# Moving the second half's layernorm statistics and two bias adds in a fused cross-attention and mixture-of-experts kernel

## The edit

VectorE's sixteen-tile statistics of x: of the last eight tiles (batches 4 to 7), six are now summed in batch 0 behind part 1 and two at part 3 of batch 0; none is left in batch 1. GpSimd's `rsqrt(2)` moves from batch 1 behind part 2 to batch 2 behind part 0, VectorE's `off_mean(2)` from batch 1, part 3, to batch 2, part 2, and ScalarE waits for it in `norm(4)` and no longer ahead of batch 2. In batches 4 and 6 GpSimd's `bias_add(b + 1)` moves from ahead of `lower(b, 3)` to behind it and `keys(b + 1, 1)`.

```diff
                 # ScalarE, norm(b)
+                    if b == X_PARTS[2][0]:
+                        act.wait_ge(mean_off_done, len(X_PARTS))
 ...
                 body(1)
-                act.wait_ge(mean_off_done, len(X_PARTS))
                 for b in range(2, B - 1):
 ...
                 # GpSimd, body(b)
                     lower(b, 0)
+                    if b == 2:
+                        rsqrt(2)
 ...
                     lower(b, 2)
-                    if b == 1:
-                        rsqrt(2)
                     if b in FINAL and not last:
                         keys(b + 1, 0)
-                    elif not last and not first:
+                    elif not last and not first and b not in FOLLOW:
                         bias_add(b + 1)
                     if b - 1 in FINAL:
                         scatter(pool, FINAL[b - 1], COPIES[6:8])
                     lower(b, 3)
                     if not last:
                         keys(b + 1, 1)
+                    if b in FOLLOW:
+                        bias_add(b + 1)
 ...
                 # VectorE, body(b), ahead of sink_zeros(b, s)
-                        if isinstance(b, int) and b == 1:
-                            if s < 2:
-                                sums(2, NT - 4 + 2 * s, NT - 2 + 2 * s)
-                            elif s == 2:
-                                variance_of_x(2)
-                            else:
-                                off_mean(2)
+                        if (b, s) == (1, 2):
+                            variance_of_x(2)
+                        if (b, s) == (2, 2):
+                            off_mean(2)
 ...
                 # VectorE, batch 0
-                    if s > 1:
-                        t0 = NT - 8 + 2 * (s - 2)
-                        sums(2, t0, t0 + 2)
+                    if s == 3:
+                        sums(2, NT - 2, NT)
                     sink_zeros(0, s)
                     find_lowest(0, s)
+                    if s == 1:
+                        sums(2, NT - 8, NT - 2)
```

## What the kernel has to compute

```python
def _layernorm(x, axis=-1, eps=1e-05):
    m = jnp.mean(x, axis=axis, keepdims=True)
    v = jnp.var(x, axis=axis, keepdims=True)
    return (x - m) / jnp.sqrt(v + eps)

# x (8, 256, 256), ctx (8, 77, 256), 16 heads of 16
x = x + tanh(g_xattn) * xattn(_layernorm(x), ctx, mask, ...)   # softmax(score * mask / 4) v, @ wo + wo_b
x = x + tanh(g_ffn) * ffn(_layernorm(x), ...)                  # softmax router, top 2 of 4 experts
# expert: (silu(x @ w1) * (x @ w3)) @ w2
```

## The kernel as it stood

| | |
|---|---|
| median of 3 runs | 482.38 us (481.15 to 483.15) |
| the profiled execution, its own time | 483.17 us |
| its span in the profile | 481.3 us |
| TensorE busy | 460.1 us, 96% of the span |
| VectorE busy | 376.4 us, 78% |
| ScalarE busy | 306.9 us, 64% |
| GpSimd busy | 198.0 us, 41% |
| mean granted TensorE clock | 0.987 |

### Its profile

How to read it: one execution, slowest core, us unless ns; L and a number is a source line. 1 busy time by engine, 2 the same in 40 slices (tenths; PEclk the granted TensorE clock), 3 DMA queues, 4 the chain that set the end, 5 groups by cost and what they waited for, 6 DMA issues and landing times.

```text
span 481.3 us, 11535 instructions
## 1 busy us (share of the span) xinstructions
PE 460.1 (96%) x3720; PEld 433.3 (90%) x3720; DVE 376.4 (78%) x849; ACT 306.9 (64%) x768; POOL 198.0 (41%) x208
## 2 busy tenths in 40 slices
PE   7989899989989999999999999999999999999995
PEld 5768788777778999999999999999999999999894
DVE  1597988978974888877888888888878878877771
ACT  2455465564437666886767767768767777776782
POOL 4657786599783052531146333303303302311312
PEclk9999999999959999999999999999999999999998
DMA  9619998752113113122114132122202102102212
GB/s 256 166 38 388 380 422 328 315 214 80 46 56 121 29 45 67 26 68 46 14 33 91 14 79 37 20 35 47 23 23 44 22 22 33 22 14 34 24 11 24
DMA packets 33824, 45.22 MB, mean 94 GB/s; under 512 B 10211, under 2 KB 30427, under 8 KB 33541
## 3 DMA queue, kind: packets, MB, share of 16 engines
q1 hardware_dynamic: 25999, 35.21, 21.8%
q0 software_dynamic: 6704, 9.04, 11.1%
q10 hardware_dynamic: 1072, 0.35, 0.4%
HBM read 32.92 MB, written 21.82 MB: 114 GB/s over the span
## 4 chain that ended last, share of the span: by engine, by line
PE 60%; DVE 24%; ACT 5%; issue 5%; POOL 2%; DMA 1%; ACTq 1%; DVEq 1%; SPq 0%; POOLq 0%
PE ps_rows L1801 18%; PE ps_wide L1821 6%; PE ps_probT L1801 6%; PE ps_misc L1821 6%; DVE w_lo L1439 5%; PE ps_wide L1630 4%; DVE w_lo L1435 3%; PE ps_misc L1652 3%; PE ps_rows L1850 2%; DVE score L1349 2%; PE ps_misc L1581 2%; DVE ps_rows L1444 2%; DVE hid_lo L1448 2%; ACT hid_hi L1036 2%; PE ps_probT L1607 2%
## 5 line engine op out<-in xcount | busy, mean ns | idle before, releaser
L1262 POOL DMA_INDIRECT out_x<-y_out,meta x35 | 63.9, 1825 | 190.7 <-ACT y_out L1058 185.7
L1439 DVE TENSOR_TENSOR w_lo<-w,w_hi 128x512 fp32r<-128x512 f32 x152 | 104.3, 686 | 13.7 <-issue 6.6
L1801 PE MATMUL ps_rows<-xt_hi,w_hi 128*128 128x256 f32 x384 | 110.8, 288 | 0.2 <-DVE xt_lo L1453 0.2
L1801 PE MATMUL ps_rows<-xt_hi,w_lo 128*128 128x256 f32 x384 | 108.8, 283 | 0.0
L1801 PE MATMUL ps_rows<-xt_lo,w_hi 128*128 128x256 f32 x384 | 108.8, 283 | 0.0
L1007 ACT CAST w_hi<-w 128x512 fp32r x152 | 95.2, 627 | 4.2 <-issue 4.0
L1801 PEld LDWEIGHTS ps_rows<-xt_hi,w_hi 128*128 128x128 f32 x384 | 73.6, 192 | 0.4 <-DVE xt_lo L1453 0.4
L1801 PEld LDWEIGHTS ps_rows<-xt_lo,w_hi 128*128 128x128 f32 x384 | 73.7, 192 | 0.0
L1801 PEld LDWEIGHTS ps_rows<-xt_hi,w_lo 128*128 128x128 f32 x384 | 73.6, 192 | 0.0
L1021 ACT ACTIVATE act_g<-ps_rows 128x256 f32<-128x256 f32 x96 | 37.3, 389 | 30.2 <-PE ps_rows L1801 25.0
L1448 DVE TENSOR_TENSOR hid_lo<-ps_rows,hid_hi 128x256 fp32r<-128x256 f32 x96 | 40.6, 423 | 16.0 <-ACT hid_hi L1036 16.0
(11 more groups left out here) (245 smaller groups left out, 1159.1 us busy)
## 6 DMA issues: line engine op xcount, KB each, us to landing
grouped<-in_pad SPq DMA_DIRECT2D x1, 10296.0 KB
w<-in_L_ffn_w SPq DMA_DIRECT2D x8, 1024.0 KB, 12.4
w2s<-in_L_ffn_w SPq DMA_DIRECT2D x4, 1024.0 KB, 13.7
xg<-grouped SPq DMA_DIRECT2D x16, 256.0 KB, 2.7
out_x<-xall SPq DMA_DIRECT2D x8, 256.0 KB, 8.4
xall<-in_x SPq DMA_DIRECT2D x1, 1024.0 KB, 12.7
xall<-in_x SPq DMA_DIRECT2D x1, 768.0 KB, 7.9
ctxT<-in_ctx_t SPq DMA_DIRECT2D x2, 308.0 KB, 5.3
```

What stands on the lines that cost most here:

```text
L1262: pool.indirect_dma_start(out, bass.IndirectOffsetOnAxis(ap=meta[:, s % 2, t, E:E + 1].bitcast(U32), axis=0), y_out[:, s % 2, t, :], None, ...
L1439: dve.tensor_tensor(w_lo[:, f % NB], unit_weights(e, f), w_hi[:, f % NB].bitcast(F32), ALU.subtract).then_inc(w_lo_done, 1)
L1801: mm = pe.matmul(ps_gu[f % NB][:, m, 0:n], lhs, rhs[:, a, c, 0:n], start=(k == 0), stop=(k % (3 * DC) == 3 * DC - 1), skip_group_check=True)
```

## Forecast, written ahead of the run

VectorE was taken to be on the path in batch 1, with TensorE nearly full beside it. The sum was 482.4 - 2.7 + 0.3 - 0.1, with the sums' 0.4 us half counted: 480.0 us, range 476.8 to 482.1.

## Timing with the edit

Change in run time: -0.36%.

| | before | changed |
|---|---|---|
| median, runs | 482.0 us, 16 | 480.48 us, 16 |
| range | 481.15 to 483.97 us | 479.21 to 481.37 us |
| ratio | | 0.9964 (95% interval 0.9953 to 0.9976) |
| profiled execution, its time and span | 483.17 and 481.3 us | 479.45 and 477.6 us |

The change makes the kernel 0.36% faster by the ratio (1.2 to 2.3 us by its interval), 1.5 us by the medians.

The account below looks back on a forecast made before the run.

Parts of the forecast that it names:

- TensorE's own idle time of 0.98, 0.63 and 1.13 us: Waits ahead of batch 1's second and fourth turnings and the next batch's x; released VectorE work wins 2.7 us in all.
- The power and the offset return in batch 2: Both moved operations run in batch 2 on engines ahead of TensorE; at most 0.3 us of them on the path.
- The six sums: Six tiles, about 2.2 us, go into VectorE's 1.85 us idle gap ahead of batch 0's third part; cost at most 0.4 us.
- In batches 4 and 6 the bias add counts for 0.1 us: Bias add no longer competes with the ranking's small operations, but TensorE barely waits for these; 0.1 us gained.
- The second stage is full: The second stage is full of TensorE's work, so an earlier start passes to the end; no separate size given.
- The clock: Half clock over 137 to 142 us; two more 2.4 us stretches give about 484.8 us, vanishing 477.6; slower: chance 0.08.

## Looking back

### Why the prediction was right in direction and too large in size

The forecast was 480.0 us (2.4 us less) with a range of 476.8 to 482.1 us; measured were 480.48 us against 482.0 us, 1.5 us less. The time looks closer than the gain is, as the forecast started from 482.4 us, the median of three runs. Its terms add up to 480.1 us, not 480.0.

The main cause of the measured gain: GpSimd's power and VectorE's mean offset no longer hold up VectorE in batch 1. With these two alone moved, the kernel took 480.01 us against 482.05 us. The times alone don't single them out, as the bias adds alone moved gave nearly as much (480.20 us); that the changed kernel's gain is theirs shows in its trace, where the whole lead of 2.7 us is there by batch 2 and none is added where the bias adds moved. The main cause of what is missing: the earlier kernel runs into a transfer that did not become earlier, the padding that fills the buffer of the rows grouped by expert. Its last packet ended at 102.77 us in the kernel before and at 103.02 us in the changed one, and GpSimd's first scatter into that buffer waits for it. With only that transfer queued ahead of the last expert's weights, the changed kernel took 477.26 us, while the same edit left the kernel before where it was (482.39 against 481.94 us).

- TensorE's own idle time of 0.98, 0.63 and 1.13 us can be won, 2.7 us in all: right in size, 2.69 us measured from a common point in batch 0 to the turning of the next x. In detail, the first wait only fell to 0.34 us, and a little more than the recorded idle time was won at the other two: with the power and the offset alone moved the lead was 2.06 us, where the two rows add up to 1.76.
- The power and the offset return in batch 2 on engines ahead of TensorE, at most 0.3 us: it was about 0.0. The offset took 0.28 instead of 1.23 us. In the kernel before it ended with a GpSimd bias add that had begun with it (44.90 to 46.16 us); in the changed kernel it came when GpSimd's lowering had only 0.26 us left (until 51.72 us). The lead of 2.65 us in batch 5 shows nothing given back.
- The six sums cost at most 0.4 us in VectorE's idle gap: 2.05 us in a 1.85 us gap, and no loss on TensorE.
- In batches 4 and 6 the bias add counts for 0.1 us, since TensorE barely waits for the ranking: this step failed. With the bias adds alone moved the kernel took 480.20 us against 482.05 us. The row of 3.18 us for a comparison of 128x64 elements was read as harmless because TensorE did not wait for it there. But the delay travels on through VectorE and GpSimd, whose gates and lowerings come later, and ends as TensorE's wait in batch 7: the context's turning there came 1.38 us earlier. The clock was higher as well (0.996 against 0.991), and likely gave a part of the time. Beside the moved statistics, though, it was worth nothing: with the bias adds put back the kernel took 480.16 us, the whole change 480.48 us. So the 0.1 us in the sum came near the truth by luck.
- The second stage is full, so an earlier start passes to the end: this step failed too. The lead did not reach the second stage whole. GpSimd's first scatter stood 1.40 us for the padding, so GpSimd kept 1.20 of its 2.42 us. Out of step with VectorE, its chain of a lowering, a key block and the moved bias add made VectorE's operation on 128x4 elements (of the experts' gates) last 1.76 instead of 0.16 us. The bias add's new place is not what starts this: with the bias adds put back the same operation took 1.71 us, behind the lowering, and TensorE waited 1.40 us; with the padding earlier and the bias adds in their new place it took 0.16 us. TensorE's wait ahead of batch 7's second turning grew from 0.86 to 1.21 us, and its lead fell from 2.65 to 2.29 us. Narrowing that one bias add to 16 of 256 columns took the wait to 0.17 us and the time to 478.50 us.
- The clock: the prediction held two more stretches at half clock possible, as the way to a slower kernel, and read the stretch from rows over 5 us; in that execution it lasted 10.24 us. The stretch did get longer on average: the mean granted clock of the changed kernel's 16 executions is 0.9889, that of the kernel before 0.9909 to 0.9918 in the three sets of runs beside the experiments. These 0.002 to 0.003 of some 480 us are 1.0 to 1.4 us of full-speed time, an upper bound of what it cost. A nearer estimate comes from the 16 executions themselves: the eight at 0.986 or 0.987 have a median of 480.69 us, the five at 0.992 or 0.993 one of 479.45 us, so 0.006 of clock goes with 1.2 us, and 0.002 to 0.003 with 0.4 to 0.6 us. With nine idle products that kept TensorE busy in batch 7 the clock was 0.998 and the time 479.34 us.

The sum, corrected: 2.65 us of lead in batch 5, less 0.36 in batch 7, less 0.4 to 0.6 of clock, gives 1.7 to 1.9 us (0.9 with the upper bound for the clock); measured were 1.5 us by the medians and 1.2 to 2.3 by the ratio's interval. And the two halves do add up where nothing is in their way: 2.69 + 1.38 = 4.07 us of lead in batch 7 with the padding queued earlier.

What stays open: how long the half-clock stretch lasts differs between executions of one kernel, so the clock's share has no interval, and the clock of the kernel before was not taken beside that of the changed one. How the 1.40 us at the scatter turn into the clash in batch 6 is followed in the traces step by step only in part; that they do is shown by the run with the padding earlier.

### What to carry to other kernels

When work becomes earlier, list what it will meet that does not: a transfer queued behind others keeps its landing time, and a wait on several semaphores that showed nothing before (0.18 us) can appear at once (1.40 us). A long operation on few elements (3.18 us for 128x64, 1.76 us for 128x4) is worth following down its chain even where TensorE does not wait for it at that place. And two halves of a change that each gain 0.5% alone and no more together were here the sign of a common obstacle; without it the kernel took 3.2 us less.

### What the runs showed of the hardware

A small VectorE operation can wait for several GpSimd operations in a row, not just for the one that runs when it comes. In the kernel before, the comparison of 128x64 elements began at 116.69 us and ended at 119.87 us; GpSimd worked meanwhile on an operation of 0.63 us (from 116.77 us) and on these two:

```profile
117.34 1.22 POOL L1181 TENSOR_TENSOR score<-score,lowest 128x616 f32<-128x616 f32 x1
118.52 1.26 POOL L1175 TENSOR_TENSOR xall<-xall,row_in 128x512 f32<-128x512 f32 x1
```

and the comparison ended only when the second of these had (119.78 us), in the gap ahead of a scatter (119.94 us). Without the bias add there it ended with the lowering, at 119.18 us (the lowering ended at 119.09), after 1.95 us. In the changed kernel it fell between two scatters (114.66 to 114.97 us) and took 0.22 us. It is not always so: an operation on 128x16 elements that began at 122.43 us in the kernel before ended at 123.63 us with the lowering (123.59 us), although GpSimd's key block followed at once. What decides between the two no run shows.

The Trainium skill says in SBUF — State Buffer, section "Who interferes with whom", that a VectorE instruction with two SBUF inputs and a GpSimd instruction that reads SBUF shut each other out for a whole instruction. The trace agrees that the comparison, which has two SBUF inputs, is held while GpSimd works, but it was held over three GpSimd instructions in a row (3.18 us) and not over one. The 1.76 us operation on the gates has a single input; the same section counts that kind (`tensor_scalar`) among those that can take both ports, and the row, 1.76 against 0.16 us, is in keeping with it.
